# Attention pieces one point later in the schedule, and ScalarE's fourth point ahead of a wait

**Profiler page.** The page is one execution under the profiler, slowest core; times in us unless marked ns, Lnnn a source line. Parts: engine busy times, 40 slices in busy tenths (PEclk is TensorE's granted clock), DMA queues, the critical chain, the costliest instruction groups (busy, mean ns, idle before and its releaser), DMA issues.

```text
span 3216.8 us, 47148 instructions; the slowest of 8 cores (3193.2 to 3216.8 us)
## 1 busy us (share of the span) xinstructions
PE 3121.2 (97%) x15800; PEld 1434.2 (45%) x15800; DVE 2051.6 (64%) x2674; ACT 1025.6 (32%) x1855; POOL 225.2 (7%) x429
## 2 busy tenths in 40 slices
PE   7999899999999999999999999999999999999999
PEld 2444344444444444444444444444444444444444
DVE  5532188877774577778887777547777212477773
ACT  4543244323331233334433333213333101144420
POOL 0000000010000011000000100000000000000000
PEclk9999999999999999999999999999999999999999
DMA  8679766688878478887657787657776796568354
GB/s 265 178 160 167 156 134 120 123 151 157 161 143 239 112 151 158 148 164 147 119 124 137 162 164 162 143 198 148 146 145 130 274 298 195 143 166 180 85 138 142
DMA packets 253001, 517.13 MB, mean 161 GB/s; under 512 B 37968, under 2 KB 156128, under 8 KB 243808
## 3 DMA queue, kind: packets, MB, share of 16 engines
q0 software_dynamic: 61200, 235.43, 41.8%
q1 hardware_dynamic: 188912, 268.21, 28.9%
q10 hardware_dynamic: 2656, 10.49, 1.1%
HBM read 606.03 MB, written 121.40 MB: 226 GB/s over the span
## 4 chain that ended last, share of the span: by engine, by line
PE 80%; DVE 7%; DMA 6%; issue 4%; ACT 2%; SPq 1%; DVEq 0%; ACTq 0%; POOLq 0%
PE p_f L754 41%; PE p_f L730 9%; PE p_gm L622 8%; PE p_f L964 6%; PE p_f L849 3%; PE p_sr L849 2%; PE p_o L849 2%; DMA s_slab<-h_in 2%; PE p_o L808 2%; PE p_f L908 1%; DMA d_g<-s_gs 1%; PE p_o L908 1%; PE p_sr L908 1%; DMA s_R<-d_hid 1%; ACT s_P L1611 1%
## 5 line engine op out<-in xcount | busy, mean ns | idle before, releaser
L754 PE MATMUL p_f<-s_F,s_slab 128*128 128x512 bf16 x4784 | 1062.0, 380 | 5.6 <-DVE s_slab L1233 3.4
L754 PEld LDWEIGHTS p_f<-s_F,s_slab 128*128 128x128 bf16 x4784 | 461.2, 98 | 547.6 <-issue 12.0
L754 PE MATMUL p_f<-s_F,s_blk 128*128 128x512 bf16 x2384 | 540.2, 384 | 7.3 <-DVE s_blk L1233 3.7
L754 PEld LDWEIGHTS p_f<-s_F,s_blk 128*128 128x128 bf16 x2384 | 230.9, 99 | 283.9 <-issue 22.3
L622 PE MATMUL p_gm<-s_wm,s_xa 128*128 128x512 bf16 x1408 | 313.4, 384 | 24.2 <-ACT s_kv L1567 13.6
L964 PE MATMUL p_f<-s_R,s_slab 128*128 128x512 bf16 x1024 | 224.6, 381 | 3.2 <-DMA s_R<-d_hid 3.2
L730 PE MATMUL p_f<-s_blk,s_slab 128*128 128x512 bf16 x944 | 221.5, 379 | 5.9 <-ACT s_tm L1656 4.6
L622 PEld LDWEIGHTS p_gm<-s_wm,s_xa 128*128 128x128 bf16 x1408 | 138.4, 99 | 198.2 <-issue 37.9
L1667 ACT ACTIVATE s_stA<-s_tm,s_cst 128x512 bf16<-128x512 f32 x188 | 134.2, 719 | 258.6 <-DVE s_tm L1285 169.3
L1132 DVE TENSOR_REDUCE s_acc<-s_prod 128x256 f32<-128x1792 f32 x64 | 207.2, 3237 | 0.0
L1266 DVE TENSOR_TENSOR s_tm<-p_f,s_tm 128x512 f32<-128x512 f32 x64 | 44.2, 690 | 193.0 <-PE p_f L754 193.0
(11 more groups left out here) (225 smaller groups left out, 3659.8 us busy)
## 6 DMA issues: line engine op xcount, KB each, us to landing
s_slab<-h_in POOLq DMA_DIRECT2D x156, 512.0 KB, 7.5
s_ksp<-d_kv SPq DMA_DIRECT2D x192, 256.0 KB, 6.2
s_blk<-h_in POOLq DMA_DIRECT2D x76, 512.0 KB, 7.6
s_slab<-w_in POOLq DMA_DIRECT2D x54, 512.0 KB, 6.1
s_F<-d_frm SPq DMA_DIRECT2D x10, 1920.0 KB, 18.4
d_hid<-s_stA SPq DMA_DIRECT2D x32, 512.0 KB, 3.6
s_slab<-d_w POOLq DMA_DIRECT2D x16, 1024.0 KB, 10.3
d_frm<-s_stA SPq DMA_DIRECT2D x30, 384.0 KB, 4.7
```

The lines of the kernel that those rows point to most:

```text
L754: mm = t.matmul(bank, wt[:, j * 128:(j + 1) * 128], s_F[i // 16][form][:, j * 512:(j + 1) * 512], start=(start and j == 0), stop=(j == 15) ...
```

**Timings so far.**

| what | value |
|---|---|
| time, median of 3 runs | 3210.7 us (3207.97 to 3216.42) |
| span of the profiled execution | 3216.8 us |
| PE busy | 3121.2 us, 97% |
| DVE busy | 2051.6 us, 64% |
| ACT busy | 1025.6 us, 32% |
| mean granted TensorE clock of the core | 0.991 |
| chain that ended last | PE 80%, DVE 7%, DMA 6%, issue 4% |
| 16 matmul instructions of a product (timeline of PE) | 3.62 us |
| VectorE addition, 128x512 out of PSUM (L1266) | mean 690 ns |

**Reference program.**

```python
# attention: 44 offsets (0..32, and 48 to 1536), 16 heads of 64
xn = rmsnorm(x); q, k, v = split(xn @ w_qkv)
src = clip(t[:, None] - offsets[None, :], 0)
scores = einsum('bhnd,bhnod->bhno', q, k[src]) * HD**-0.5 + pos_bias.T    # masked where t < offset
out = einsum('bhno,bhnod->bhnd', softmax(scores), v[src])
x = x + out * sigmoid(xn @ w_gate + b_gate) @ w_out
x = x + silu(rms2(x) @ w_ffn_gate) * (rms2(x) @ w_ffn_up) @ w_ffn_down
# deep feed-forward
h = silu((x0 @ w1.T) * s1) * ((x0 @ w2.T) * s2)
h = gelu((h @ h1.T) * s_h1)      # 4096 x 4096
h = gelu((h @ h2.T) * s_h2)      # 4096 x 4096
y = (h @ w3.T) * s3
```

**Patch.** In the table of points, the scores go from 1 to 2 points behind the unit's start, `soft` and `exps` from 2 to 3, `weigh` from 4 to 5, `total` from 5 to 6, `PT` and `ptcopy` from 6 to 7, `gT` and `gcopy` from 11 to 12, the store from 12 to 13, and the loads of the unit after next and of the table by one. `qkT`, `prod`, `sums`, `values` (9) and `close` (10) stay. In an H step ScalarE runs the pieces of the fourth point before it waits for the fifth product, where it ran them behind the gelu of that product.

```diff
         put(att_t, base[u], "qkT", u)
         put(att_a, base[u], "qkcopy", u)
-        put(att_t, base[u] + 1, "scores", u)
+        put(att_t, base[u] + 2, "scores", u)
         put(att_v, base[u], "prod", u)
         put(att_v, base[u] + 1, "sums", u)
-        put(att_v, base[u] + 2, "soft", u)
-        put(att_a, base[u] + 2, "exps", u)
-        put(att_v, base[u] + 4, "weigh", u)
-        put(att_v, min(base[u] + 5, n_used - 1), "total", u)
-        put(att_t, base[u] + 6, "PT", u)
-        put(att_a, base[u] + 6, "ptcopy", u)
+        put(att_v, base[u] + 3, "soft", u)
+        put(att_a, base[u] + 3, "exps", u)
+        put(att_v, base[u] + 5, "weigh", u)
+        put(att_v, min(base[u] + 6, n_used - 1), "total", u)
+        put(att_t, base[u] + 7, "PT", u)
+        put(att_a, base[u] + 7, "ptcopy", u)
         put(att_t, base[u] + 9, "values", u)
         put(att_v, base[u] + 10, "close", u)
-        put(att_t, base[u] + 11, "gT", u)
-        put(att_a, base[u] + 11, "gcopy", u)
-        put(att_s, base[u] + 12, "store", u)
+        put(att_t, base[u] + 12, "gT", u)
+        put(att_a, base[u] + 12, "gcopy", u)
+        put(att_s, base[u] + 13, "store", u)
         if u + 1 < NU:
             put(att_s, base[u] + 3, "kvload", u + 1)
         if u + 2 < NU:
-            put(att_s, base[u] + 6, "load", u + 2)
+            put(att_s, base[u] + 7, "load", u + 2)
         if u % 16 == 15 and u + 1 < NU:
-            put(att_s, base[u] + 4, "table", u // 16 + 1)
+            put(att_s, base[u] + 5, "table", u // 16 + 1)
...
             attend(p0 + 1)
             attend(p0 + 2)
+            attend(p0 + 3)
             a.wait_ge(t_h, 7 * g + 5)
...
             hidden(g, "C11", pA)
-            attend(p0 + 3)
```

**After the run.** The edit cost 2.2% of the run time.

The changed kernel took 3279.1 and 3288.9 us in its undisturbed runs, against 3205.4 to 3216.4 us before: ratio 1.0222, 95% interval 1.0192 to 1.0252, about 71 us slower.

What follows compares the result with a forecast made beforehand. PE, 97% busy, was taken as the bound, so only its waits could change: -24 + 39 + 6 = +21 us, shaded to +17 since stalls give other engines time. Forecast 3228 us, range 3205 to 3247.

Steps and rivals of the forecast that it cites:

- The side: Whole kernel: slower, by +21 us shaded to +17; chance of slower by over 0.3% 0.62, faster by over 0.3% 0.14.
- The scores' waits go: Scores on PE: one more point removes nearly all 6 waits for ScalarE's copy of k, 9.6 us.
- 39 us of waits for gcopy: Points shared by gT(u) and qkT(u + 2): PE stands still for ScalarE's copy, averaged 1.25 us, times 31: about +39 us.
- the least stall: Shared point of gT(u) and qkT(u + 2): PE waits at least about 0.55 us, signal back included.
- 1.7 to 2.1 us for a gelu: Pair's first and last points: ScalarE first has a 0.72 us gelu and waits for an addition; stall 1.7 to 2.1 us.
- 31 stalls: Points shared by gT(u) and qkT(u + 2): 31 stalls, averaged 1.25 us each.
- Waits for close go: gT on PE: one more point removes nearly all 13 waits for VectorE's close, 15.8 us.
- VectorE's work costs nothing: VectorE's total and next prod now often share a point; nothing was counted for it.
- The slack of the pair's additions: VectorE's additions of a pair have a product or two of slack, so the shared point costs nothing.
- 6 us in the output stage: Last unit's values run after the second output group, delaying the evacuation the third group needs: about +6 us.

**Why the prediction was wrong.**

The prediction forecast 3228 us (range 3205 to 3247): about 24 us of waits of gT and of the scores go, 39 us of waits for `gcopy` come because gT(u) and qkT(u + 2) fall on one point, 6 us come in the output stage, and VectorE's shifted work costs nothing. Here gT is the transposes of a unit's gated output, `gcopy` ScalarE's copy of them out of PSUM, qkT the transposes of q and k, PT those of the softmax's P, and `close` VectorE's last step ahead of gT; a unit's pieces stand at numbered points behind its start. The kernel took 3284 us, ratio 1.0222. The side was right; the size was off by a factor of four (17 us forecast, some 71 measured).

**The main cause of the measured outcome is that PT and its copy moved with the softmax.** With these two alone put back one point the kernel took 3242 us and not 3284: 42 of the some 71 us (48 by the ratios, 1.0222 and 1.0073; the second one's interval is 0.9999 to 1.0147). Three things hang on that move. (1) PT of unit u + 1 no longer stands between gT(u) and qkT(u + 2) where they share a point: the waits for `gcopy` are 21.4 us with PT back and 38.4 us without (there the last unit's PT alone was held), on one core. (2) PT and the scores of the next unit keep their distance of one or two points, so the scores wait for the copy of P where they had waited for the copy of k: 10.3 us, and none with PT back. (3) The last unit's PT falls behind the last point. Holding that one PT inside took 16.5 us off (3267.5 us) and brought the output stage from 307 to 287 us.

- **"The scores' waits go": this step failed.** The scores wait for two copies, and the prediction looked at the one that the table of waits named. The other one moved along. When the scores, the softmax and its exps moved and PT did not, the waits did go.
- **"39 us of waits for gcopy" came out at 41 us, by luck: the prices were wrong in both directions.** The prediction took 0.55 us as the least stall. At a shared point it was 0.73 us, in 18 of the 32 such points, and about 1.2 us at the second point of a pair, where ScalarE first had a product to copy; with gT's move alone it was 0.28 us where ScalarE was free, since PT filled the time, and the waits were 19.4 us in all. The prediction also averaged in 1.7 to 2.1 us for a gelu at the first and last point of a pair. No shared point is one of those: by the table 24 are the second, third or fourth point of a pair and 8 are up points. At four up points ScalarE now first loads the table for the silu (1.28 us), and the stall is 2.96 us, where gT alone had 1.23 us. It forecast 31 stalls; there were 36, one at each of the 32 shared points and four at places where gT and qkT stand one point apart.
- **"Waits for close go": right**, 13.9 us on one core to none. But with gT's point taken away again and the rest of the change kept they were 36.8 us and the time 3293.7 us: the extra point paid for a lateness that the same change had made.
- **"VectorE's work costs nothing": this step failed.** Weigh and total (VectorE's products and sums of the far values) one point later, with the load behind them and nothing else, cost 1.24% (3260.2 us): waits for close rose from 14 to 32 us and waits for VectorE's gated products of the up steps from none to 14 us. The slack of the pair's additions was there; that of close, which comes behind them in VectorE's order, was not. In the full change with the last unit's PT held, these put back took off 8 us (20 by the ratios) and not 40, since gT's extra point gives close its room; the costs of the parts don't add up.
- **"6 us in the output stage": the mechanism was right, the term mis-sized.** The first wait was 6.8 us as forecast. But two more groups waited for an evacuation (15.6 us in all with the first), and the clock fell behind them: 18 us.
- **Not seen at all:** about 9 us in the middle that no wait shows (PE's busy time less the loss to a lower clock), 8.4 us of waits for the gelu behind exps, and the clock.

What stays open: the share of weigh and total within the full change (2 to 20 us), and what remains with PT back, 29 us by the times and 23 by the ratio. In the traces of that run these are 20 us in the middle, of which 13 are waits: 21.4 us for `gcopy` and 8.3 for the gelu against 13.9 for `close` and 6 for the scores that are gone. The waits for the gelu need both the later exps and ScalarE's new order: with the order alone there was one, of 0.5 us, and with the exps and scores later but the old order none.

The wait of qkT for `gcopy` is for a bank, not for data: qkT writes the first 768 columns of `p_T` and `gcopy` reads the last 256, and both lie in the tensor's one row of 2 KB in each partition. The Trainium skill, page "PSUM — Partial Sum Buffer", section "PSUM bank collisions raise a hardware error", says: "Semaphore-guard PSUM by bank × quadrant (by bank is the simple version), not by address." No run here left the guard out.

**What to carry to other kernels.**

A piece of work that moves in a schedule takes along what it hides: look for what stood between two others at the same point, not only for what depends on it. Where a wait is for several things, list all of them and move them all, or the wait only changes its name. And where items follow each other through a table of steps, check the last item by itself: when one of its pieces slips past the end of the table, it waits for the steps of the next stage, here 14 us each.

**What the runs showed of the hardware.**

**A short stall of qkT costs more than its wait.** PE's busy time in the middle part, less the loss to a lower clock, is 2088 us before, and 2095 to 2098 us in the kernels with 32 to 44 waits of qkT for `gcopy`: 0.2 to 0.3 us more per wait. Two places add up to it. First an unstalled gT and the product behind it, and unstalled transposes of q and k and the product behind them (core 5, the kernel with weigh and total one point later):

```profile
749.81 0.28 PE L648 MATMUL p_T<-s_id,s_qu 128*128 128x128 bf16 x2
749.92 0.28 PE L653 MATMUL p_T<-s_id,s_kvt 128*128 128x128 bf16 x2
750.03 3.62 PE L754 MATMUL p_f<-s_F,s_blk 128*128 128x512 bf16 x16
...
804.75 0.28 PE L662 MATMUL p_T<-s_id,s_gd 128*128 128x128 bf16 x2
804.86 3.62 PE L754 MATMUL p_f<-s_F,s_slab 128*128 128x512 bf16 x16
```

Then a stall of the changed kernel:

```profile
1182.81 0.28 PE L662 MATMUL p_T<-s_id,s_gd 128*128 128x128 bf16 x2
...
1183.82 0.27 PE L648 MATMUL p_T<-s_id,s_qu 128*128 128x128 bf16 x2 [0.73 <-ACT s_gd L1626]
...
1184.18 0.59 PE L754 MATMUL p_f<-s_F,s_blk 128*128 128x512 bf16 x2
```

Unstalled, the next instruction starts 0.11 us behind the start of gT; ahead of a stall all of gT's 0.28 us counts as busy, 0.17 us more. And from qkT to the product it is 0.22 us unstalled and 0.36 us behind the stall, 0.14 us more. Waits of gT for `close` cost less of this kind (2090 us with 22 such waits on core 5).

**The clock falls after long waits, and that costs time of its own.** The output stage of the changed kernel, by stretches of 50 us:

```profile
2564.00:2614.00 50.00, 40.63 (x183) 17.82 (x182) 5.28 (x9) 1.75 (x2) 1.58 (x3) 0.90 0.51 187
2614.00:2664.00 50.00, 47.49 (x222) 21.39 (x220) 2.57 (x2) 0.39 (x1) 2.64 (x5) 1.00 0.84 273
2664.00:2714.00 50.00, 43.70 (x187) 18.99 (x188) 5.14 (x4) 0.00 (x0) 1.05 (x2) 0.93 0.92 275
2714.00:2764.00 50.00, 50.00 (x233) 22.69 (x232) 16.27 (x22) 6.22 (x4) 1.58 (x3) 1.00 0.61 197
```

The granted clock is 0.90 and 0.93 in the stretches with the waits and 1.00 in the other two: a mean of time at 2.4 GHz and time at 1.2 GHz. The group behind the 6.8 us wait took 16.22 us, the one behind 4.3 us of waiting 15.66 us, an undisturbed one of 64 matmuls 13.98 us: 2.2 and 1.7 us more. The Trainium skill, page "TensorE: Matmul & The Clock Gate", section "What's actually happening", has the default state as the throttled one, which activity releases; the trace agrees as to the fall, after idle time, and the return, under work. With gT's move alone the loss by clock in the middle part was 4.3 us against 12.6 us before. Part of that is a wait of 4.7 us for `close` that it took away: behind it, from 1687.4 to 1712.2 us on core 5, the granted clock before was 0.86, a loss of 3.5 us. The 38 waits for `gcopy` with a mean of 0.5 us show no loss of their own: on core 5 the granted clock was under 0.99 in two of 86 stretches of 25 us, and each of these held another wait, of 1.9 us or more.
